# Thirteen down products of a mixture-of-experts layer as three fp32r products of high and low halves

### Which function is being tuned?

```python
x = x + cross_attention(layernorm(x), ctx, Wq, bq, Wk, bk, Wv, bv, Wo, bo)   # 2 x 512 tokens of 128, 16 heads
xn = layernorm(x)
# mixture of 16 experts, H = I = 128, the best 4 per token, on xf = tokens of xn
xf = xn.reshape(-1, 128)
z = xf * rsqrt(mean(xf * xf) + EPS) * norm_scale
logits = z @ wg + bg
vals, idx = top_k(logits, 4)
gate_full = scatter(softmax(vals), idx)                # tokens x 16
h = einsum('th,ehd->etd', z, w1) + b1[:, None, :]      # up product, 128 -> 256
a = minimum(h[..., ::2], 7.0)
b = clip(h[..., 1::2], -7.0, 7.0)
s = a * sigmoid(1.702 * a) * (b + 1.0)
y = einsum('eti,eih->eth', s, w2) + b2[:, None, :]     # down product, 128 -> 128
t = einsum('eth,te->th', y, gate_full)
return x + (xn + t)
```

### What was edited?

The down products of steps 16 to 28 (batch 1, experts 0 to 12) become three fp32r matmuls each: `w2h` by `sgh`, `w2l` by `sgh`, `w2h` by `sgl`. ACT rounds `w2` to `w2h` once, in four pieces of four experts (128x512), and POOL subtracts to get `w2l`. In each of the thirteen steps ACT rounds `sg` to `sgh`, and `sgl = sg - sgh` is made by DVE for the seven even steps (in DVE's step n+2) and by POOL for the six odd ones. Four more steps, 18, 21, 24 and 27, have `bt` made on ACT. The new weight tiles take the SBUF range of `pr`, which attention has done with. ACT's program has the four weight pieces ahead of steps 10, 15, 16 and 17.

```diff
--- before.py
+++ after.py
@@ -80,10 +80,13 @@
 NORM_STEPS = ((0, 0, T // 2), (0, T // 2, T), (1, 0, T))
 STEPS = B * E
 RING = 8
-ON_SCALAR = (0, 2, 3, 4, 6, 7, 10, 11)
+ON_SCALAR = (0, 2, 3, 4, 6, 7, 10, 11, 18, 21, 24, 27)
 ON_VECTOR = tuple(n for n in range(STEPS) if n not in ON_SCALAR)
 HALVES = (slice(0, N // 2), slice(N // 2, N))
 SHIFTS = (0, 1, 3, 2, 4, 5, 6, 7)
+THREE = tuple(range(E, STEPS - 3))
+LOW_POOL = THREE[1::2]
+LOW_VECTOR = THREE[0::2]
 Q = 4
 QUADS = E // Q
 
@@ -139,7 +142,12 @@
         qT = sb("qT", [D, B, N])
         mx = sb("mx", [P, B, G, NB])
         mxd = sb("mxd", [P, G, N], FP32R)
-        pr = sb("pr", [P, B, G, N])
+        with nc.sbuf_tensor("pr", [P, B, G, N], FP32) as pr:
+            pass
+        w2h = sb("w2h", [I, E, D], FP32R)
+        w2l = sb("w2l", [I, E, D], FP32R)
+        sgh = [sb(f"sgh{s}", [I, N], FP32R) for s in range(4)]
+        sgl = [sb(f"sgl{s}", [I, N], FP32R) for s in range(4)]
         den = sb("den", [P, N])
         rc = sb("rc", [P, NB, HG])
         rs = sb("rs", [D, N])
@@ -251,6 +259,8 @@
         b1p_made = sem("b1p_made"); lmb_made = sem("lmb_made")
         gb_psum = sem("gb_psum")
         w1h_made = sem("w1h_made"); w1l_made = sem("w1l_made")
+        w2h_made = sem("w2h_made"); w2l_made = sem("w2l_made"); sgh_made = sem("sgh_made")
+        low_vector = sem("low_vector"); low_pool = sem("low_pool")
         hb_psum = sem("hb_psum"); ha_psum = sem("ha_psum")
         ge_made = sem("ge_made"); bt_made = sem("bt_made"); below_made = sem("below_made"); above_made = sem("above_made")
         pg_made = sem("pg_made"); sg_made = sem("sg_made")
@@ -364,6 +374,12 @@
                 nc.gpsimd.tensor_scalar(r1p[:, b], r1[:, b], 1.0, None, ALU.add).then_inc(nmr_made, 1)
                 pool.wait_ge(mr_made, b + 1)
                 nc.gpsimd.tensor_scalar(nmr[:, b], mr[:, b], -1.0, None, ALU.mult).then_inc(nmr_made, 1)
+
+            def low_product(n):
+                pool.wait_ge(sgh_made, n - THREE[0] + 1)
+                pool.wait_ge(down_done, n - NS + 1)
+                nc.gpsimd.tensor_tensor(sgl[n % NS][:], sg[n % NS][:], sgh[n % NS][:].bitcast(FP32),
+                                        ALU.subtract).then_inc(low_pool, 1)
 
             def choice_1():
 
@@ -414,9 +430,20 @@
             power_1(1)
             choice_1()
 
+            pool.wait_ge(gate_made, B)
+            for q in range(QUADS):
+                pool.wait_ge(w2h_made, q + 1)
+                at = slice(q * Q, (q + 1) * Q)
+                nc.gpsimd.tensor_tensor(w2l[:, at], w2_sb[:, at], w2h[:, at].bitcast(FP32),
+                                        ALU.subtract).then_inc(w2l_made, 1)
+
+            for n in LOW_POOL[:3]:
+                low_product(n)
             pool.wait_ge(sum0_made, 1)
             pool.wait_ge(baseT_made, 1)
             nc.gpsimd.tensor_tensor(o_sb[:, 0], sum0[:], baseT[:, 0], ALU.add).then_inc(o0_made, 1)
+            for n in LOW_POOL[3:]:
+                low_product(n)
 
 
         @block.vector
@@ -624,11 +651,19 @@
                 nc.vector.scalar_tensor_tensor(sg[n % NS][:], ge[n % NS][:], GELU_AT_LIMIT, pg[n % 2][:],
                                                ALU.min, ALU.mult).then_inc(sg_made, 1)
 
+            def low_product(n):
+                dve.wait_ge(sgh_made, n - THREE[0] + 1)
+                dve.wait_ge(down_done, n - NS + 1)
+                nc.vector.tensor_tensor(sgl[n % NS][:], sg[n % NS][:], sgh[n % NS][:].bitcast(FP32),
+                                        ALU.subtract).then_inc(low_vector, 1)
+
             def step(n):
                 if n in ON_VECTOR:
                     upper(n)
                 product(n - 1)
                 gated(n)
+                if n - 2 in LOW_VECTOR:
+                    low_product(n - 2)
 
             nc.vector.memset(warm[:], 0.0).then_inc(warm_set, 1)
             moments(0, 0, 2)
@@ -804,10 +839,25 @@
                 nc.scalar.activation(bt[n % NS][:], bt[n % NS][:], ACT.Relu, bias=two_l[:], scale=-1.0
                                      ).then_inc(above_made, 1)
 
+            def high_down(q):
+                if q == 0:
+                    act.wait_ge(ov_psum, B)
+                    act.wait_ge(den_psum, B)
+                act.wait_ge(w2_in[q], 16)
+                at = slice(q * Q, (q + 1) * Q)
+                nc.scalar.copy(w2h[:, at], w2_sb[:, at]).then_inc(w2h_made, 1)
+
+            def high_product(n):
+                act.wait_ge(sg_made, n + 1)
+                act.wait_ge(down_done, n - NS + 1)
+                nc.scalar.copy(sgh[n % NS][:], sg[n % NS][:]).then_inc(sgh_made, 1)
+
             def step(n):
                 activate(n)
                 if n in ON_SCALAR:
                     upper(n)
+                if n - 1 in THREE:
+                    high_product(n - 1)
 
             act.wait_ge(pk_in, 16)
             project_out(0)
@@ -854,16 +904,22 @@
             high_part(2)
             step(7)
             step(8)
-            for n in range(9, 13):
-                step(n)
+            step(9)
+            high_down(0)
+            step(10)
+            step(11)
+            step(12)
             bases(0)
             step(13)
             gates(1)
-            for n in range(14, 16):
-                step(n)
+            step(14)
+            high_down(1)
+            step(15)
             base_out(0)
-            for n in range(16, 18):
-                step(n)
+            high_down(2)
+            step(16)
+            high_down(3)
+            step(17)
             act.wait_ge(down_done, E)
             nc.scalar.copy(sum0[:], ACC[0][:]).then_inc(sum0_made, 1)
             step(18)
@@ -1087,6 +1143,18 @@
                 b, e = divmod(n, E)
                 if b == 0 and e % Q == 0:
                     pe.wait_ge(w2_in[e // Q], 16)
+                if n in THREE:
+                    pe.wait_ge(w2l_made, e // Q + 1)
+                    pe.wait_ge(sgh_made, n - THREE[0] + 1)
+                    nc.tensor.matmul(ACC[b][:], w2h[:, e], sgh[n % NS][:], start=False, stop=False, skip_group_check=True)
+                    nc.tensor.matmul(ACC[b][:], w2l[:, e], sgh[n % NS][:], start=False, stop=False, skip_group_check=True)
+                    if n in LOW_POOL:
+                        pe.wait_ge(low_pool, LOW_POOL.index(n) + 1)
+                    else:
+                        pe.wait_ge(low_vector, LOW_VECTOR.index(n) + 1)
+                    nc.tensor.matmul(ACC[b][:], w2h[:, e], sgl[n % NS][:], start=False, stop=False,
+                                     skip_group_check=True).then_inc(down_done, 1)
+                    return
                 pe.wait_ge(sg_made, n + 1)
                 nc.tensor.matmul(ACC[b][:], w2_sb[:, e], sg[n % NS][:], start=False, stop=last,
                                  skip_group_check=True).then_inc(down_done, 1)
```

### What did one profiled run look like?

The page is one execution under the profiler, slowest core; times in us unless marked ns, Lnnn a source line. Parts: engine busy times, 40 slices in busy tenths (PEclk is TensorE's granted clock), DMA queues, the critical chain, the costliest instruction groups (busy, mean ns, idle before and its releaser), DMA issues.

```text
span 112.8 us, 1495 instructions
## 1 busy us (share of the span) xinstructions
PE 105.2 (93%) x427; PEld 65.6 (58%) x428; DVE 90.3 (80%) x216; ACT 55.9 (50%) x104; POOL 37.9 (34%) x55
## 2 busy tenths in 40 slices
PE   5999789959979999999999999999999999999990
PEld 2564233616857567677666646666667666666640
DVE  0497967973899999638999998888986888888871
ACT  4123455688769642896399723325822433223300
POOL 1063899499149926990190000003100000000000
PEclk9999999999999999999999999999999999999999
DMA  2859991000000897413200009995355320000002
GB/s 63 290 144 293 335 310 43 3 0 6 0 0 12 227 312 280 166 50 93 93 0 0 3 24 250 227 317 144 104 169 165 106 93 0 0 0 0 0 0 93
DMA packets 8551, 12.44 MB, mean 110 GB/s; under 512 B 1072, under 2 KB 3904, under 8 KB 8544
## 3 DMA queue, kind: packets, MB, share of 16 engines
q1 hardware_dynamic: 8256, 12.05, 34.9%
q10 hardware_dynamic: 288, 0.32, 0.8%
HBM read 11.77 MB, written 0.59 MB: 110 GB/s over the span
## 4 chain that ended last, share of the span: by engine, by line
PE 86%; ACT 5%; DVE 5%; issue 1%; DVEq 0%; ACTq 0%
PE bank L1091 24%; PE bank L1051 13%; PE bank L1052 12%; PE bank L1055 12%; PE bank L884 5%; PE bank L934 3%; ACT pr L742 2%; PE bank L913 2%; PE bank L941 2%; PE bank L1043 2%; PE bank L904 2%; ACT qT L731 1%; PE bank L1031 1%; PE bank L976 1%; PE bank L954 1%
## 5 line engine op out<-in xcount | busy, mean ns | idle before, releaser
L792 ACT ACTIVATE ge<-bank,b_sb 128x512 f32<-128x512 f32 x32 | 21.8, 683 | 30.3 <-PE bank L1055 29.0
L1051 PE MATMUL bank<-xh,w1h 128*128 128x512 f32 x64 | 34.9, 545 | 0.0
L1091 PE MATMUL bank<-sg,w_sb 128*128 128x512 f32 x62 | 31.4, 593 | 0.0
L1052 PE MATMUL bank<-xh,w1l 128*128 128x512 f32 x64 | 25.4, 398 | 0.0
L1055 PE MATMUL bank<-xlo,w1h 128*128 128x512 f32 x64 | 25.3, 395 | 0.0
L624 DVE SCALAR_TENSOR_TENSOR sg<-ge,pg 128x512 f32<-128x512 f32 x31 | 22.0, 710 | 1.2 <-ACT ge L792 1.0
L597 DVE TENSOR_SCALAR bt<-bank,b1p 128x512 f32<-128x512 f32 x24 | 17.9, 748 | 5.5 <-PE bank L1055 5.5
L1051 PEld LDWEIGHTS bank<-xh,w1h 128*128 128x128 f32 x64 | 12.1, 188 | 8.4 <-DVE bt L597 3.4
L1052 PEld LDWEIGHTS bank<-xh,w1l 128*128 128x128 f32 x64 | 12.1, 189 | 6.5 <-issue 5.0
L614 DVE SCALAR_TENSOR_TENSOR pg<-bt,gates 128x512 f32<-128x512 f32 x23 | 15.7, 683 | 0.0
L1091 PEld LDWEIGHTS bank<-sg,w_sb 128*128 128x128 f32 x62 | 11.6, 188 | 4.3 <-issue 1.7
(11 more groups left out here) (111 smaller groups left out, 119.0 us busy)
## 6 DMA issues: line engine op xcount, KB each, us to landing
gates<-gate_rows SPq DMA_DIRECT2D x29, 256.0 KB, 4.0
w_sb<-in_w SPq DMA_DIRECT2D x4, 512.0 KB, 7.6
w_sb<-in_w SPq DMA_DIRECT2D x4, 256.0 KB, 7.9
x_sb<-in_x SPq DMA_DIRECT2D x2, 256.0 KB, 3.9
out<-o_sb SPq DMA_DIRECT2D x1, 256.0 KB, 3.4
out<-o_sb SPq DMA_DIRECT2D x2, 128.0 KB, 1.8
cx<-in_ctx ACTq DMA_DIRECT2D x1, 160.0 KB, 3.8
pk<-in_first ACTq DMA_DIRECT2D x1, 148.5 KB, 4.4
```

The source lines that it names most:

```text
L792: nc.scalar.activation(ge[n % NS][:], HA[n % 2][:], ACT.Gelu_apprx_sigmoid, bias=b1_sb[:, n % E:n % E + 1]).then_inc(ge_made, 1)
L1051: nc.tensor.matmul(dst[:], high, xh[:, b], start=True, stop=False)
L1052: nc.tensor.matmul(dst[:], low, xh[:, b], start=False, stop=False)
L1091: nc.tensor.matmul(ACC[b][:], w2_sb[:, e], sg[n % NS][:], start=False, stop=last, skip_group_check=True).then_inc(down_done, 1)
```

### How long did it take before?

| | before |
|---|---|
| median of three runs | 114.52 us |
| the profiled execution, its own time | 114.57 us |
| its span in the profile | 112.8 us |
| PE busy | 105.2 us, 93% |
| DVE busy | 90.3 us, 80% |
| ACT busy | 55.9 us, 50% |
| POOL busy | 37.9 us, 34% |
| granted TensorE clock | 0.998 of full speed |
| PE's share of the chain that ended last | 86% |
| DVE busy, 80 to 90 us and 90 to 100 us | 8.34 and 8.73 us |
| ACT busy in the same two stretches | 3.80 and 3.22 us |
| one POOL 128x512 fp32 add, SBUF to SBUF | 1.283 us |

### Did it help?

The edit cost 6.1% of the run time.

The changed kernel took 121.69 us (median; 121.48 to 124.77 in four runs) against 114.64 us for the kernel before on the same chip. The ratio is 1.0614, with a 95% interval of 1.0584 to 1.0645: 7.1 us slower.

What follows compares the result with a forecast made beforehand. DVE and ACT were taken to bound batch 1: DVE idle 5.4 us against 4.3, with 1.5 us more work, gives 2.6; less tail overlap and 0.3 us won, 1.5 us later: 116.0 us, range 114.4 to 117.4.

Steps and rivals of the forecast that it cites:

- Three fp32r products are cheaper than the fp32 one: PE, batch 1 down products: three fp32r take 0.70 us, 0.16 less than the fp32 one; 2.0 us gained over thirteen steps.
- DVE's load stays near PE's: DVE, batch 1: seven subtractions add 4.2 us, four `bt` leave, 2.7 us; mean load near 2.05 us a step, under PE's.
- the weight halves on POOL: Weight halves on ACT and POOL: they fit into idle time and cost at most some tenths of a us.
- DVE stands still while ACT makes bt: DVE, steps 18, 21, 24, 27: idle about 2.2, 0.9, 1.4 and 0.9 us, 5.4 against 4.3 before.
- strongest way to the other side: Two-step slack from product to down product absorbs ACT-step waits; PE stays the limit, about 113.0 us; faster by over 0.3%: 0.15.
- PE was followed only as a supplier: PE in batch 1: a step would want 2.11 us of it, and its 2.0 us gain is spent waiting.
- an overlap at the tail: End of the kernel: an overlap taken off the 2.6 us loss, with no size of its own given.

### Why was the prediction wrong?

The forecast was 116.0 us, slower by 1.5 us, with a range of 114.4 to 117.4. The changed kernel took 121.69 us against 114.64: the direction was right, but the loss was 7.1 us, over four times as large.

**The main cause.** Two things, each enough for more than half of the loss. First, a loop in the order of the engines. PE's third product of a down step waits for `sgl`; on DVE `sgl` stands behind the `pg` of a later step; in four steps that `pg` waits for `bt` from ACT; and ACT's `ge` and `bt` wait for PE and for DVE's `sg`. With POOL's subtractions replaced by memsets, so that this loop was left alone, the kernel took 120.12 us (118.90 where the mean granted clock was 1.0). Second, a POOL subtraction of SBUF tiles that is under way holds up a DVE operation that reads two SBUF tiles. With `bt` of the four steps back on DVE, so that this was left alone, it took 118.49 us. With both removed it took 113.37 us, 1.0 us faster than before; with both, 121.69. They overlap: time that DVE loses to POOL ahead of a wait for ACT comes off that wait. The first wait for `bt` was 2.17 us in the changed kernel and 3.70 without POOL's reads. They also add up at one place: of PE's first stop of 3.20 us, about 1.1 is the lengthening of `sgl` by POOL, and the stop was 2.12 us without POOL's reads.

**Three fp32r products are cheaper than the fp32 one: right.** The prediction took 0.70 us for three, from the spacing of the up products, against 0.86, and so 2.0 us over thirteen steps. With both causes removed the three products took 0.70 us, and half of the 2.0 us reached the end; DVE was busy for the whole of 90 to 100 us in that kernel, so that it had become the limit there.

**DVE's load stays near PE's: right in its count, wrong in its lengths.** The seven subtractions are 0.6 us each, as forecast. What was missing is that DVE's other operations grow. Beside a POOL subtraction `pg` went from 0.68 to 1.77 us, `sgl` to 1.75 and `sg` to 1.11, while `bt`, whose one tile input is in PSUM, stayed at 0.73. The prediction said that the weight halves on POOL fit into idle time and cost some tenths, and put what POOL's `sgl` does to DVE at nothing. Removing the reads of POOL's subtractions was worth 5.1 us (118.49 to 113.37) once `bt` was on DVE. The trace of the kernel before did hold a sign of it: its longest `sg`, 1.12 us in place of 0.68, ran beside POOL's one addition of 128x512.

```profile
78.67 1.12 DVE L624 SCALAR_TENSOR_TENSOR sg<-ge,pg 128x512 f32<-128x512 f32 x1
...
77.96 1.28 POOL L419 TENSOR_TENSOR o_sb<-sum,baseT 128x512 f32<-128x512 f32 x1 [19.02 <-ACT sum L868]
```

The Trainium skill, SBUF — State Buffer, section "Who interferes with whom", states the rule: "A DVE instruction with two SBUF inputs contends with a GpSimd instruction that reads SBUF", and one that only writes does not disturb it. These runs agree on both halves: 1.75 us for `sgl` beside a subtraction, 0.68 beside a memset. With all thirteen `sgl` on DVE the kernel took 121.42 us, no slower than with six of them on POOL: those six took 3.0 us from DVE by their rows and spared it 3.6. The Trainium skill, Perfetto Trace Analysis, section "Optimizing Scalar/DVE Operations", warns that moving work between these two might not help; here it did not.

**DVE stands still while ACT makes bt: right, but it was the wrong loss.** The prediction found 5.4 us of such waits by following DVE; the changed kernel's trace showed 8.2. In the kernel before such waits are harmless. With only `bt` of the four steps moved to ACT and nothing else changed, DVE waited 7.6 us and the kernel took 114.43 us, exactly the time of before. Here the prediction's own "strongest way to the other side", that the two-step slack absorbs them, held.

**PE was followed only as a supplier: the step that failed.** The prediction let PE run at its own pace, and judged the end by DVE and ACT. The slack exists for `sg`, which is made ahead of the waiting `pg`, and not for `sgl`, which was put behind it. PE stood 3.20 us for the `sgl` of step 16, and 7.3 us in the steps of batch 1. Each stop also put off the up products behind it, from which ACT makes the next `ge` and `bt`; how much of the later waits comes from that was not separated. Putting the subtraction ahead of `pg`, two lines in DVE's step, brought the kernel from 121.69 to 118.89 us with all the work still there. Also left out was ACT's copy of batch 0's sum, which sits just ahead of `ge` of step 18 and waits for the down product of step 15. In the kernel with `bt` alone moved PE had finished the even half of step 18 at 76.42 us, and `ge` began at 77.79, behind the copy. The wait for `bt` was 3.70 us there, in place of the 2.2 forecast. Last, the forecast's sum took about 0.8 us off for an overlap at the tail (2.6 - 0.3 - 1.5) and gave no row for it.

**What stays open.** With POOL's reads removed and `bt` on ACT, the time went with the granted clock (118.90 us at a mean of 1.0, 120.1 at 0.983), and its trace has a stretch at half clock, so the loop itself costs between 4.6 and 5.8 us. How the gain of 1.6 to 2.8 us from removing POOL's reads there splits into less contention and other stops was not tried.

### What carries over to other kernels?

A wait is cheap or dear by what stands behind it in the same engine's order. When an operand is added for the engine that bounds the kernel, follow when it is made on the helper, operation by operation, behind every wait there, and put it ahead of anything that waits for a third engine. Before work moves to GpSimd, list the DVE operations beside it that read two SBUF tiles: in this kernel such a move cost DVE nearly as much as it spared it. And take two suspects away together as well as one by one, since here each hid about half of the other's price (moving `bt` back gave 3.2 us with POOL's subtractions and 6.7 without).

### What did the runs show of the hardware that was not expected?

DVE and POOL did not slow each other evenly: by the rows, DVE stood until POOL was done. Beside POOL's `sgl`, which ran from 80.80 to 82.13 us, DVE's `sgl` begun at 80.93 ended at 82.68, 0.55 us after POOL. With `bt` back on DVE, the `sg` and the `pg` that were lengthened also ended 0.54 and 0.55 us after POOL's row. A DVE operation that begins with POOL's loses 1.1 us, one that begins 1.05 us after it 0.43. Where DVE began first, POOL's row grew instead: its `sgl` at 86.53 us took 2.23 us in place of 1.33, beside two DVE rows of 0.68.

Waits of a few microseconds on PE can cost again in clock. Windows of the changed kernel's trace:

```profile
79.00:82.00 3.00, 0.53 (x3) 0.10 (x1) 1.69 (x2) 2.97 (x7) 1.20 (x1) 1.00 0.19 55
82.00:84.00 2.00, 1.26 (x5) 1.05 (x6) 2.00 (x4) 0.87 (x3) 0.13 (x1) 0.99 0.40 128
84.00:87.00 3.00, 3.00 (x8) 2.30 (x7) 3.00 (x6) 1.90 (x3) 0.47 (x1) 0.50 0.32 76
98.00:101.00 3.00, 0.20 (x2) 0.12 (x2) 2.54 (x3) 1.45 (x3) 1.33 (x1) 1.00 0.66 172
101.00:104.00 3.00, 3.00 (x8) 2.33 (x9) 2.81 (x5) 0.62 (x1) 0.00 (x0) 0.51 0.37 94
```

After each of the two long stops (3.20 and 2.81 us) the granted clock was 0.50, the 1.2 GHz level, for about 3 us, and products started 0.43 us apart in place of 0.23. It does not follow from the length of a stop alone. At a mean clock of 0.995 to 1.0 the same program had a span shorter by 3.3 us, and with POOL's subtractions replaced by memsets a stop of 1.82 us was followed by about 3 us at 0.50, while one of 2.12 us was not.
